# A four-layer graph network on one core: the layer-norm scales leave VectorE, and two results are read from their PSUM bank

### What is the reference?

```python
def _layernorm(x, axis=-1, eps=1e-05):
    m = jnp.mean(x, axis=axis, keepdims=True)
    v = jnp.var(x, axis=axis, keepdims=True)
    return (x - m) / jnp.sqrt(v + eps)

# L0: norm, 8-head masked attention (q = k = v), residual, norm, MLP with gelu, residual
# L1: projection h, logits l_src + l_dst for 4 heads, leaky relu, mask, softmax, times h
# L2, L3: one head, scores (hidden * a) @ hidden.T, leaky relu, mask, softmax, times hidden
x = _layernorm(x + L0(x, adj), axis=-1)
x = _layernorm(x + L1(x, adj), axis=-1)
x = _layernorm(x + L2(x, adj), axis=-1)
x = _layernorm(x + L3(x, adj), axis=-1)
```

### What does the change do?

The scales of ln2, lnf, ln_x2 and ln_x3 become ScalarE activations, Identity(rs * x + shift), where shift is minus mean times rs; GpSimd computes minus and shift in two more small instructions in each `roots` of these four. The scales of ln1 and ln_out become GpSimd instructions with mean and rs as scalars, right behind their roots. ScalarE no longer copies ends C and D: `attend` reads bank OR itself and writes OC, and the bank is released when it has. Nearly all offsets are new (the tables SCORES, LEAKY, EXPS, WEIGHTS, HEAD_VALUES, ROW_VALUES, RESULTS, WHEN_* and X_*), while graphs still begin 14 units apart; of these tables the diff is cut to the part with the moved work.

```diff
-ENDS = ["A0", "A1", "B", "C", "D"]
+ENDS = ["A0", "A1", "B"]
...
 WHEN_DVE = {
-    "ln1_stats": -14.375, "ln1_scale": -12.75, "bias0": -10.3125, "group_a0": 17.375, "group_a1": 21.375,
-    "ln2_stats": 22.0625, "ln2_scale": 23.25, "mlp": 27.5625, "lnf_scale": 28, "bias1": 27.0625, "group_b": 42.1875,
-    "x2_stats": 43.0625, "x2_scale": 43.1875, "attend2": 48.75, "x3_scale": 49.9375, "attend3": 59.3125,
-    "out_scale": 60.5625,
+    "ln1_stats": -14.548828125, "bias0": -8.560546875, "group_a0": 18.5625, "group_a1": 22.578125,
+    "ln2_stats": 23.0625, "mlp": 28.9375, "bias1": 28.75, "group_b": 43, "x2_stats": 43.8125, "attend2": 50.125,
+    "attend3": 60.4375,
...
 WHEN_ACT = {
-    "gelu": 26.625, "look": -5.328125,
+    "gelu": 27.9375, "look": -1.994140625, "ln2_scale": 24.1875, "lnf_scale": 29.501953125, "x2_scale": 44.5,
+    "x3_scale": 51.125,
...
+OC_RANK = ranks({"C": WHEN_DVE["attend2"], "D": WHEN_DVE["attend3"]})
+OC_TURN = {n: result for result, n in OC_RANK.items()}
...
-        oc_v = [steps("oc2_v", NT), steps("oc3_v", NT)]
+        oc_v = [steps("oc2_v", NT - 1), steps("oc3_v", NT - 1)]
...
-            def __init__(self, name):
+            def __init__(self, name, roots=4):
                 self.st, self.mv = sb(name + "_st", [P, NT, 6]), sb(name + "_mv", [P, NT, 2])
                 self.ve, self.rs = sb(name + "_ve", [P, NT]), sb(name + "_rs", [P, NT])
+                self.shift = None
+                if roots == 4:
+                    self.minus, self.shift = sb(name + "_minus", [P, NT]), sb(name + "_shift", [P, NT])
                 self.stat = steps(name + "_stat", 2 * NT)
-                self.root = steps(name + "_root", 2)
+                self.root = steps(name + "_root", roots)
                 self.done = steps(name + "_done", NT)
 
             def stats(self, dve, b, src):
@@ -291,22 +301,33 @@
                     dve.bn_aggr(self.mv[:, t, :], self.st[:, t, :]).then_inc(self.stat.sem, 1)
 
             def roots(self, pool, b):
+
                 pool.wait_ge(self.stat.sem, self.stat.upto(b, 2 * NT))
                 if b:
                     pool.wait_ge(self.done.sem, self.done.upto(b, 0))
                 pool.tensor_scalar(self.ve[:, :], self.mv[:, :, 1], EPS, None, ALU.add).then_inc(self.root.sem, 1)
+                if self.shift is not None:
+                    pool.tensor_scalar(self.minus[:, :], self.mv[:, :, 0], -1.0, None, ALU.mult).then_inc(self.root.sem, 1)
                 pool.wait_ge(self.root.sem, self.root.upto(b, 1))
                 pool.tensor_tensor(self.rs[:, :], self.ve[:, :], mhalf[:, :], ALU.pow).then_inc(self.root.sem, 1)
-
-            def scale(self, dve, b, src, dst):
-                dve.wait_ge(self.root.sem, self.root.upto(b, 2))
+                if self.shift is not None:
+                    pool.wait_ge(self.root.sem, self.root.upto(b, 3))
+                    pool.tensor_tensor(self.shift[:, :], self.minus[:, :], self.rs[:, :], ALU.mult).then_inc(self.root.sem, 1)
+
+            def scale(self, act, b, src, dst):
+                act.wait_ge(self.root.sem, self.root.upto(b, 4))
                 for t in range(NT):
-                    root = self.rs[:, t:t + 1].broadcast_to([P, D])
-                    dve.scalar_tensor_tensor(out=dst[:, t, :], in0=src[:, t, :], scalar=self.mv[:, t, 0:1], in1=root,
-                                             op0=ALU.subtract, op1=ALU.mult).then_inc(self.done.sem, 1)
-
-        ln1, ln2, lnf, ln_x2, ln_x3, ln_out, ln_g = (
-            Norm(name) for name in ("ln1", "ln2", "lnf", "ln_x2", "ln_x3", "ln_out", "ln_g"))
+                    act.activation(dst[:, t, :], src[:, t, :], ACT.Identity, bias=self.shift[:, t:t + 1],
+                                   scale=self.rs[:, t:t + 1]).then_inc(self.done.sem, 1)
+
+            def scale_here(self, pool, b, src, dst):
+                pool.wait_ge(self.root.sem, self.root.upto(b, 2))
+                for t in range(NT):
+                    pool.tensor_scalar(dst[:, t, :], src[:, t, :], self.mv[:, t, 0:1], self.rs[:, t:t + 1],
+                                       ALU.subtract, ALU.mult).then_inc(self.done.sem, 1)
+
+        ln2, lnf, ln_x2, ln_x3 = (Norm(name) for name in ("ln2", "lnf", "ln_x2", "ln_x3"))
+        ln1, ln_out, ln_g = (Norm(name, roots=2) for name in ("ln1", "ln_out", "ln_g"))
...
                     ln_out.roots(pool, b)
+                    if b:
+                        pool.wait_ge(s_out, 16 * b)
+                    ln_out.scale_here(pool, b, OC, xo)
...
                     ln1.roots(pool, b)
+                    if b:
+                        pool.wait_ge(q_v.sem, q_v.upto(b, 0))
+                    ln1.scale_here(pool, b, xin[b % 3], qn)
...
-                elif end == "B":
+                else:
                     if b:
                         act.wait_ge(s_x, turned("ob", b - 1))
                     act.wait_ge(s_value, valued("B", NT - 1, b))
                     act.activation(OT[2][:, :], OR[:, :], ACT.Copy).then_inc(s_orev, 1)
-                else:
-                    norm = ln_out if end == "C" else ln_x3
-                    before = sum(1 for c in range(B) if RESULT_RANK["D" if end == "C" else "C", c] < RESULT_RANK[end, b])
-                    if before:
-                        act.wait_ge(norm.done.sem, norm.done.upto(before, 0))
-                    act.wait_ge(s_value, valued(end, 0, b))
-                    act.activation(OC[:, :, :], OR[:, :].rearrange("p (t c) -> p t c", t=NT), ACT.Copy).then_inc(s_orev, 1)
 
...
+                if (b := on(at, WHEN_ACT["ln2_scale"])) is not None:
+                    if b:
+                        act.wait_ge(s_x, turned("yT", b - 1))
+                    ln2.scale(act, b, xr, yn)
+                if (b := on(at, WHEN_ACT["lnf_scale"])) is not None:
+                    if b >= 2:
+                        act.wait_ge(cB_v.sem, cB_v.upto(b - 1, 0))
+                    if b:
+                        act.wait_ge(s_x, turned("x1T", b - 1))
+                    lnf.scale(act, b, sumx, x1[b % 2])
+                if (b := on(at, WHEN_ACT["x2_scale"])) is not None:
+                    if b:
+                        act.wait_ge(ln_x3.stat.sem, ln_x3.stat.upto(b, 0))
+                        act.wait_ge(s_saved, 16 * b)
+                        act.wait_ge(s_value, valued("C", 0, b - 1))
+                    ln_x2.scale(act, b, cB, x2)
+                if (b := on(at, WHEN_ACT["x3_scale"])) is not None:
+                    if b:
+                        act.wait_ge(ln_out.stat.sem, ln_out.stat.upto(b, 0))
+                        act.wait_ge(s_value, valued("D", 0, b - 1))
+                    ln_x3.scale(act, b, OC, x3)
...
             def attend(k, xprev, b):
-                dve.wait_ge(s_orev, RESULT_RANK["CD"[k], b] + 1)
+                dve.wait_ge(s_value, valued("CD"[k], 0, b))
                 dve.reciprocal(rdC[:, k, :], sums[:, k, :]).then_inc(oc_r[k].sem, 1)
+                before = OC_RANK["CD"[k], b]
+                if before:
+                    norm = ln_x3 if OC_TURN[before - 1][0] == "C" else ln_out
+                    dve.wait_ge(norm.done.sem, norm.done.upto(OC_TURN[before - 1][1], NT))
                 dve.wait_ge(oc_r[k].sem, oc_r[k].upto(b, 1))
                 for t in range(NT):
-                    dve.scalar_tensor_tensor(out=OC[:, t, :], in0=OC[:, t, :], scalar=rdC[:, k, t:t + 1],
-                                             in1=xprev[:, t, :], op0=ALU.mult, op1=ALU.add).then_inc(oc_v[k].sem, 1)
+                    ins = dve.scalar_tensor_tensor(out=OC[:, t, :], in0=OR[:, D * t:D * (t + 1)], scalar=rdC[:, k, t:t + 1],
+                                                   in1=xprev[:, t, :], op0=ALU.mult, op1=ALU.add)
+                    if t < NT - 1:
+                        ins.then_inc(oc_v[k].sem, 1)
+                ins.then_inc(s_orev, 1)
+                dve.wait_ge(oc_v[k].sem, oc_v[k].upto(b, NT - 1))
+                dve.wait_ge(s_orev, RESULT_RANK["CD"[k], b] + 1)
...
-                if (b := on(at, WHEN_DVE["lnf_scale"])) is not None:
-                    if b >= 2:
-                        dve.wait_ge(cB_v.sem, cB_v.upto(b - 1, 0))
-                    if b:
-                        dve.wait_ge(s_x, turned("x1T", b - 1))
-                    lnf.scale(dve, b, sumx, x1[b % 2])
...
                     attend(0, x2, b)
-                    dve.wait_ge(oc_v[0].sem, oc_v[0].upto(b, NT))
                     ln_x3.stats(dve, b, OC)
-                if (b := on(at, WHEN_DVE["x3_scale"])) is not None:
-                    if b:
-                        dve.wait_ge(s_value, valued("D", 0, b - 1))
-                    ln_x3.scale(dve, b, OC, x3)
                 if (b := on(at, WHEN_DVE["attend3"])) is not None:
...
```

More of the change, by code:

```diff
@@ L45 @@
 SCORES = {
[7 rows of a table removed]
[9 rows of a table added]
 }
 LEAKY = {
-    ("B", 0): 32.75, ("B", 1): 33.5625, ("B", 2): 37.375, ("B", 3): 38.8125, ("C", 0): 44.9375, ("D", 0): 54.8125,
```

(64 more changed lines are left out.)

### What did one profiled run look like?

The page is one execution under the profiler, slowest core; times in us unless marked ns, Lnnn a source line. Parts: engine busy times, 40 slices in busy tenths (PEclk is TensorE's granted clock), DMA queues, the critical chain, the costliest instruction groups (busy, mean ns, idle before and its releaser), DMA issues.

```text
span 1502.5 us, 27986 instructions
## 1 busy us (share of the span) xinstructions
PE 1301.4 (87%) x9166; PEld 749.4 (50%) x9166; DVE 1221.0 (81%) x3361; ACT 1051.9 (70%) x2097; POOL 438.6 (29%) x602
## 2 busy tenths in 40 slices
PE   0787879999999898999999998999999998987764
PEld 0223344555545554555545555545545555655553
DVE  4655778898989989898989989898989879585842
ACT  1245767868696877868686878878696867866641
POOL 2232433141514233141414243241415122222010
PEclk9999999999999999999999999999999999999886
DMA  6534411413061513324041614223051601010000
GB/s 129 99 84 83 103 37 57 75 48 83 29 106 37 110 38 76 63 62 85 13 106 37 110 37 83 56 62 85 20 98 40 99 9 37 9 37 9 8 14 9
DMA packets 119634, 89.55 MB, mean 60 GB/s; under 512 B 46016, under 2 KB 102976, under 8 KB 119488
## 3 DMA queue, kind: packets, MB, share of 16 engines
q1 hardware_dynamic: 119488, 87.73, 27.4%
HBM read 63.84 MB, written 14.68 MB: 52 GB/s over the span
## 4 chain that ended last, share of the span: by engine, by line
PE 37%; DVE 33%; issue 14%; ACT 6%; POOL 4%; SPq 3%; DMA 3%; DVEq 0%; ACTq 0%; POOLq 0%
PE S L1007 12%; DVE x L305 6%; PE T L1029 6%; DVE spill L779 6%; DVE Y L797 5%; DVE Y L789 4%; PE X L1103 4%; PE X L1096 3%; PE T L1023 3%; PE OA L1044 2%; DVE qn L305 2%; PE T L1024 2%; PE OR L1054 2%; PE OR L1066 2%; DVE OC L851 2%
## 5 line engine op out<-in xcount | busy, mean ns | idle before, releaser
L779 DVE CUSTOM_DVE_ANT_0 spill<-S,bias 128x512 bf16<-128x512 f32 x512 | 336.0, 684 | 90.8 <-PE S L1007 90.4
L642 ACT ACTIVATE PT<-T 128x512 f32<-128x512 f32 x512 | 297.4, 594 | 135.5 <-PE T L1024 117.6
L789 DVE CUSTOM_DVE_ANT_0 Y<-S,bias 128x512 f32<-128x512 f32 x384 | 256.1, 688 | 93.5 <-PE S L1007 93.4
L631 ACT ACTIVATE Y<-Y 128x512 f32<-128x512 f32 x384 | 274.9, 717 | 50.5 <-DVE Y L797 49.1
L1029 PE MATMUL T<-identf,Y 128*128 128x128 f32 x1536 | 251.1, 289 | 38.0 <-ACT Y L631 19.8
L644 ACT ACTIVATE PT<-T 128x512 f32<-128x512 f32 x384 | 224.1, 596 | 77.5 <-PE T L1029 74.5
L1029 PEld LDWEIGHTS T<-identf,Y 128*128 128x128 f32 x1536 | 187.5, 147 | 167.2 <-ACT PT L644 69.7
L1007 PE MATMUL S<-stR,stL 96*128 96x512 bf16 x512 | 195.7, 398 | 33.5 <-DMA stR<-query_parts 28.9
L797 DVE SCALAR_TENSOR_TENSOR Y<-Y 128x2052 f32<-128x2052 f32 x96 | 220.6, 2298 | 1.8
L1023 PE MATMUL T<-stR,stL 99*128 99x512 bf16 x512 | 197.5, 386 | 6.8 <-ACT PT L642 5.5
L1024 PE MATMUL T<-mask,identh 128*128 128x512 bf16 x512 | 195.8, 382 | 0.0
(11 more groups left out here) (131 smaller groups left out, 1945.1 us busy)
## 6 DMA issues: line engine op xcount, KB each, us to landing
adji<-in_adj SPq DMA_DIRECT2D x16, 1024.0 KB, 5.6
adjj<-in_adj SPq DMA_DIRECT2D x16, 1024.0 KB, 5.8
stL<-query_parts SPq DMA_DIRECT2D x96, 128.0 KB, 4.5
stR<-query_parts SPq DMA_DIRECT2D x96, 128.0 KB, 6.7
xin<-in_x SPq DMA_DIRECT2D x16, 256.0 KB, 3.5
layer_result<-x SPq DMA_DIRECT2D x16, 256.0 KB, 2.3
out<-xo SPq DMA_DIRECT2D x16, 256.0 KB, 6.3
query_parts<-qTh SPq DMA_DIRECT2D x16, 128.0 KB, 1.7
```

The source lines that it names most:

```text
L631: act.activation(y, y, ACT.Exp, bias=Y[n % 2][:, i, N:N + 1], scale=-1.0, accum_out=total).then_inc(s_exp, 1)
L642: act.activation(dst, src, ACT.Exp, scale=D0 ** -0.5).then_inc(s_weighed, 1)
L779: dve.tensor_tensor_reduce(out=spill[:, n % NT, :], in0=src, in1=bias0[b % 2][:, i, :], scale=1.0, scalar=-3e38, op0=ALU.add, op1=ALU.max, ...
L789: dve.tensor_tensor_reduce(out=Y[r % 2][:, i, 0:N], in0=src, in1=bias1[b % 2][:, rows, :], scale=-1.0, scalar=3e38, op0=ALU.add, op1=ALU.m ...
```

### How fast was the old version?

| what | value |
|---|---|
| the profiled execution's own time | 1504.34 us |
| its span | 1502.5 us |
| TensorE matmul busy (PE) | 1301.4 us, 87% |
| VectorE busy (DVE) | 1221.0 us, 81% |
| ScalarE busy (ACT) | 1051.9 us, 70% |
| GpSimd busy (POOL) | 438.6 us, 29% |
| mean granted TensorE clock | 0.968 of full speed |
| chain that ended last, by engine | PE 37%, DVE 33%, issue 14%, ACT 6%, POOL 4% |

### What did the forecast say?

The prediction took TensorE to bound the steady part (282.13 of 300 us busy), VectorE just behind. About 20 us of steady idle time and 1 or 2 us from two copies at the end gave 1481 us, range 1460 to 1506 us.

### Did it help?

Change in run time: -5.5%.

The changed kernel takes 1421.01 us (median of 4 runs, 1418.86 to 1422.09) against 1501.46 us for the kernel before beside it: a ratio of 0.9453, 95% interval 0.9435 to 0.947.

What follows compares the result with a forecast made beforehand.

Steps and rivals of the forecast that it cites:

- only TensorE's idle time could be won: Whole kernel: TensorE's own work stays the same, so a gain can come only from the time it stands idle.
- The idle time of the steady part: TensorE in the steady part: idle about 6%, some 70 us over 1,200 us, that could be won.
- about 20 us of the steady idle time to go: TensorE in the steady part: waits for slow scales shrink and the score ring is read earlier, winning about 20 us.
- The two terms that it had: About 20 us of TensorE's steady idle time, and 1 or 2 us from two copies leaving the chain at the end.
- the 1 or 2 us that they were given at the end of the chain alone: End of the kernel: two ScalarE copies of 598 ns leave the chain, winning 1 or 2 us.
- TensorE's waits for slow scales shrink, and the scores be read earlier: TensorE and score ring, steady part: both effects together should remove about 20 us of idle time.
- a scale of 128 columns with a mean of 925 ns: VectorE's scale from cB: 925 ns, where the mean of all 384 scales is 514 ns.
- The price of a scale on ScalarE: ScalarE's 256 new scales: 340 ns each, 87 us, from a 259 ns copy and an 89 ns difference between copies.
- ScalarE gains 68 us: ScalarE: 87 us of scales come, 19.1 us of copies leave; 76% to about 81% busy in the steady part.
- GpSimd has room: GpSimd: it can take the work moved to it; no size was given.
- The way to the other side: ScalarE's in-order waits for GpSimd's roots stall TensorE 0.5 us at 64 norms, 32 us; slower by over 0.3%: chance 0.16.
- the prediction's rival: ScalarE waiting for GpSimd's roots: 32 us lost against 20 won, ending at 1515 us; slower by over 0.3%: chance 0.16.

### Why was the prediction wrong?

The measured time is 1421.0 us against 1501.5 us, and the prediction gave 1481 us with 1460 to 1506 us. The direction was right, the cause that it priced was not the main one.

The main cause of the gain is the new order of the pieces, not the moved work. With all scales and copies where they were and only the new places, the kernel took 1446.2 us against 1504.8 us: 58.6 us, or 3.8 of the 5.5 per cent. Reading the last layers' results from their bank, instead of from a copy that ScalarE makes, brought 12.2 us more (1446.2 to 1434.0 us), and moving all six scales off VectorE another 11 us (the ratio to the kernel before went from 0.9529 to 0.9453; 13 us by the medians). In the other direction, the moved work at the old places took 1636.2 us against 1504.1 us.

Point by point:

- That only TensorE's idle time could be won was right in the main: the span got 82.3 us shorter, and 68.4 us of it were idle time. The other 13.9 us were busy time of the same 9166 matmuls, which the prediction took as fixed; the mean granted clock was 0.968 before and 0.983 after. The idle time of the steady part was put at some 70 us; from 100 to 1300 us it was 92.5 us and fell to 39.2.
- The step that failed is the sum: "about 20 us of the steady idle time to go". It priced only the moved scales and copies, and had no term at all for the new places, though they were named in the change. The missing term was 58.6 us. The two terms that it had come to 22 us, and at the new places the moved work brought about 25 us (1446.2 to 1421.0 us). That nearness is partly luck: the scales brought 11 to 13 us and not 20, and the copies 12.2 us and not the 1 or 2 us that they were given at the end of the chain alone.
- The prediction let TensorE's waits for slow scales shrink, and the scores be read earlier. Only the second came from the moved work. At the new places, moving the six scales took TensorE's waits for a scaled x from 14.9 to 12.4 us, but those for VectorE to empty the banks of the scores from 23.0 to 4.6 us; with ScalarE's copies of the results there as well they were 30.7 us. The waits for a scaled x went with the order: 44.9 us before, 15.6 us with the new places alone.
- The prediction named a scale of 128 columns with a mean of 925 ns, and looked for the cure in taking it off VectorE. Such a length can be a collision with another engine, and then an order can cure it too; this was shown for the scale of the next layer, that of x3, with a mean of 774 ns. It ran beside two GpSimd additions of 1.27 us and took 3.08 us for four; with those additions moved behind another GpSimd piece, and nothing else changed, the four took 1.14 us and the kernel 1480.3 us against 1505.2 us. The scale with 925 ns itself still took 808 ns in the new order, yet TensorE's wait behind it fell from 15.7 to 2.8 us: there it was the places, as far as the traces show, and not the length.
- The price of a scale on ScalarE was too low: the means of the four are 478 to 517 ns and not 340, and their groups fill 105.5 us and not 87. The estimate added a difference seen in copies from PSUM to a copy from PSUM, but these scales read SBUF and take two pointers; no run separates the two. The sum, "ScalarE gains 68 us", was not too low for all that: its busy time in the whole kernel rose by 52.1 us (1051.9 to 1104.0). Instructions in a row overlap in the trace (four of the shortest scales fill 1.64 us and not 4 x 478 ns); what else makes the difference stays open. It cost nothing that shows, as ScalarE reached 88% in the steady part (262.9 of 300 us) and TensorE was busy 98.5% beside it. The Trainium skill, "ScalarE: Activation LUTs", section "What ACT_TABLE_LOAD costs", states an activation with immediate scale and bias as 186 ns plus 0.833 ns a column, and about 93 ns for each pointer operand; with two pointers and 128 columns that is an estimate of 479 ns, and the trace agrees with 478 ns at its shortest group.
- "GpSimd has room" held: its busy time rose from 438.6 to 615.5 us. But the two scales moved there brought nothing: with them back on VectorE the kernel took 1421.0 us.
- The way to the other side, ScalarE standing in order for GpSimd, is real at the old places. There ScalarE stood 38.8 us for GpSimd's shifts, TensorE 66.1 us for the query parts behind GpSimd's scales, and the kernel lost 132 us, where the prediction's rival had it lose 12. The new places avoid it.

Why freeing 143 us of VectorE (81 to 73% busy in the whole kernel) brought so little: with the new places and all six scales on VectorE, TensorE was already busy 293.7 of 300 us. Before, VectorE looked like the second limit with 271.8 of 300 us; at nearly that load (267.8 of 300 us) it held TensorE little once its pieces no longer came late, by the 23.0 us of waits for the banks of the scores in the whole kernel.

What stays open: which other pieces of the order make the rest of its 58.6 us, some 34 us if the collision is worth as much there. The trace with only the new places shows TensorE's wait for copies from T before the values of the first layer at 4.3 us instead of 17.3, and the wait before the transpose of x2 at 2.8 us instead of 15.7, but neither was moved alone. The split between order and copies could also shift: ScalarE's two copies and VectorE's six scales had no places in the new order and were given some for these runs, and with one of the copies a little earlier the kernel took 1470.5 us and not 1446.2.

### What carries over to other kernels?

When engines run fixed orders, a change of places is a change of its own: price it apart, by looking in the trace for pieces whose consumer waits, and for instructions that take two or three times their shortest time. Such a long instruction need not be dear: it can collide with another engine, and then moving the other one by one place in its order can bring more (25 us here) than moving the work away (11 us for six scales). Moving work without its places can lose more than it wins (132 us here), and letting the waiting piece come later, instead of the late one earlier, may only hand the wait on: with TensorE's transpose of x3 put later, 23 us of wait before it went, 20 us came back before the scores behind it and 13 us at the next user of its bank, and the kernel won 5 us.

### What did the runs show of the hardware?

VectorE's instructions with two inputs in SBUF and GpSimd's instructions held each other up in both directions. VectorE's scale of 128 columns has a median of 348 ns and a longest of 1431 ns in one group, the long ones beside GpSimd's additions. Where GpSimd does the scale, it pays, as the timeline of the changed kernel shows for one graph:

```profile
780.28 6.27 POOL L326 TENSOR_SCALAR xo<-OC,ln_out_mv,ln_out_rs 128x128 f32<-128x128 f32 x4 [0.18 <-POOL ln_out_rs L312]
...
781.01 1.22 DVE L846 TENSOR_SCALAR bias<-adji 128x2048 bf16<-128x2048 int32 x1
...
782.87 2.33 DVE L838 SCALAR_TENSOR_TENSOR Y<-Y 128x2052 f32<-128x2052 f32 x1
```

Four scales took 6.27 us there and 3.14 us where VectorE ran neither of these; the two VectorE instructions inside last 3.55 us together, about the difference. The first of them, which turns int32 into bf16, has only one input, and it holds GpSimd too. In the kernel before it runs beside the inverse root of the last norm in 11 of the 16 graphs, and that root takes 1.98 us there, ending as the VectorE instruction does. Elsewhere a root takes 1.04 us. The cast behind it takes 1.42 us, and 0.61 us at its shortest:

```profile
739.16 1.98 POOL L299 TENSOR_TENSOR ln_out_rs<-ln_out_ve,mhalf 128x4 f32<-128x4 f32 x1
...
739.88 1.22 DVE L805 TENSOR_SCALAR bias<-adji 128x2048 bf16<-128x2048 int32 x1
740.16 1.42 POOL L500 CAST QP<-qn 128x512 bf16<-128x512 f32 x1
```

VectorE's passes over S and bias, with one input in PSUM, ran beside GpSimd's additions at their usual 0.69 us.

The Trainium skill, "SBUF — State Buffer", section "SBUF: two separate sides", states this as a lock: VectorE's instructions with two inputs in SBUF and GpSimd's share a pair of ports, and whichever starts first keeps it for its whole instruction. The traces agree, with 1.14 against 3.08 us for the same four scales.

ScalarE's scale of 128 columns from SBUF took 477 to 537 ns in every case; GpSimd's took 786 ns at its shortest, against 337 ns on VectorE.
